# Seven rotating PSUM banks for the up products, an earlier third and fourth pair, and gathers at other steps, in a fused cross-attention and feed-forward kernel

## The chip, the cores and the metric

One core of a Trainium2 chip runs the whole program. The metric is the device time of one execution in microseconds, lower is better. Everything is float32.

## The reference

The input x is 2048 rows of 512 (32 batches of 64), ctx 2048 rows of 128. What is computed, cut down:

```
x = x + tanh(g_xattn) * xattn(layernorm(x), ctx)
x = x + tanh(g_ffn)   * ffn(layernorm(x))

xattn, per batch (C = 64 channels, N = 512, M = 128):
  q = Wq up; k = Wk down; v = Wv down
  attention = softmax(q^T k / sqrt(64))         # 512 x 128
  result = Wskip up + v attention^T

ffn (16 heads of 32, M = 128):
  t = t[:, perm]                                # columns permuted
  t = gelu(t_head @ up_head)                    # 32 -> 128 per head
  t = t @ down_head                             # 128 -> 32 per head
  t = t[:, unperm]
```

## The kernel before, in words

The 2048 rows are 16 **pairs** of two batches (128 rows). Each engine's queue is an order written out by hand in `step(i)` functions, and semaphores tie the engines together; there is no scheduler. The attention stage works on a pair q like this:

- POOL: `layernorm_1(q)` writes `xn` (L287), `normalise(q, b)` multiplies the exponentials of half b by the inverse sums into `pn` (L296), `rstd_1` and `rstd_2` compute the layernorm factors, `layernorm_2(q)` writes `xn2` (L277).
- PE: `keys_values(q)`, `scores(q)` (L379), `probs_transposes(q, b)` (L390), `skip(q)` (L413), `attention(q)` (L421), `turn(q)` (L437), which transposes x1 and its layernorm so that the features come to lie on the partitions.
- DVE: `maximum` (L618), `inverse` (L624), `residual` (L632), statistics, and the copy of the transposed probabilities of half 1 (L194).
- ACT: `exps(q, b)` (L558), the copy of the transposed probabilities of half 0, `store_kqv` (L571), `store_turned` (L549), which copies the turned pair out of PSUM.
- SP: each turned pair goes to a DRAM scratch by two DMAs of 256 KB (L239) in descriptors of 512 bytes.

PE's step i holds transposes(i - 1, 0), scores(i), transposes(i - 1, 1), skip(i - 1), keys_values(i + 2), attention(i - 1), turn(i - 2). Scores(2) stands a step early. The PSUM has eight banks, seen as four `wide` tensors of two banks: `wide[0]` scores, `wide[1]` transposed probabilities, `wide[2]` turned pairs, `wide[3]` keys and values and x1.

The permutation is done by **gathers**: indirect DMAs that POOL issues (L306). The scratch has three parts (pairs 0 to 7, 8 to 11, 12 to 15); each part is gathered by four DMAs, one for each 128 features. `gather(0, t)` moves 128 x 2048 values, the gathers of parts 1 and 2 move 128 x 1024. The four gathers of part 0 stand at the ends of POOL's steps 12, 13, 14 and 15. `gather(1, 0)` and `gather(1, 1)` follow, then step 16 (the second layernorm of pair 15), `gather(1, 2)`, `gather(1, 3)`, `scatter(0)`, `scatter(1)`, the four gathers of part 2, which wait until pair 15 is in the scratch, and the other fourteen scatters (L313), which write the results to their permuted places.

The feed-forward stage has 16 **tiles** (four chunks of 512 rows x four groups of four heads). Tile k: two up units, each of two products of 32 x 128 by 512 columns into the two banks of one `wide` tensor (L463); two gelus on ACT, 128x1024 each, into `hidden` (L593); four down products into one bank (L479); `result(k)` on DVE adds the residual (L656). Which `wide` an up unit takes:

- units 0 to 7: `wide[0]` and `wide[1]` in turn; from unit 8 on the three of `wide[2]`, `wide[0]`, `wide[1]` in turn. A unit waits for the gelu of the unit that had its banks before.
- down tiles take the two banks of `wide[3]` in turn, and down tile k waits for result(k - 2).

PE's order there is: up tile k, down tile k - 1. Up units 0 to 5 and down tiles 0 and 1 are mixed with the last pair's attention and the turns of pairs 14 and 15.

Of the kernel before, what the change touches and what calls it, by code (L numbers as in the profile page):

```python
# [15 lines left out]
def build_block(nc, x, ctx, perm, gates, wkq_in, wvs_in, up, down, out):  # L16
# [28 lines left out]
    with es:  # L45
# [11 lines left out]
        hidden = [sb(f"hidden{k}", [P, 2, CH]) for k in range(4)]  # L57
# [34 lines left out]
        wide = [es.enter_context(nc.psum_tensor(f"wide{b}", [P, 2, 512], F32)) for b in range(4)]  # L92
# [5 lines left out]
        down_bank = [kqv_bank, x1_bank]  # L98
# [70 lines left out]
        UNIT_BANKS = [n % 2 if n < 8 else (2, 0, 1)[(n - 8) % 3] for n in range(2 * TILES)]  # L169

        def wide_of(n):
            return wide[UNIT_BANKS[n]]

# [69 lines left out]
        def _(pool):  # L243
# [73 lines left out]
            def step(i):  # L317
# [12 lines left out]
                if 12 <= i < 12 + NT:  # L330
                    gather(0, i - 12)
# [5 lines left out]
            for i in range(PAIRS):  # L337
                step(i)
            gather(1, 0)
# [13 lines left out]
        def _(pe):  # L353
# [86 lines left out]
            def up_unit(n):  # L440
# [5 lines left out]
                before = [m for m in range(n) if UNIT_BANKS[m] == UNIT_BANKS[n]]  # L446
                if before:

                    pe.wait_ge(s_gelu, before[-1] + 1)
                elif UNIT_BANKS[n] == 0:  # L450
                    pe.wait_ge(s_up, 16)

                    pe.wait_ge(s_exp, 2 * PAIRS)
                elif UNIT_BANKS[n] == 1:
# [3 lines left out]
                else:  # L458

                    pe.wait_ge(s_turn_sb, PAIRS)  # L460
                for e in range(2):
                    rows = slice((2 * j + e) * DH, (2 * j + e + 1) * DH)
                    last = pe.matmul(wide_of(n)[:, e, :], up_sb[rows, t, :], ffn_in[h][rows, t, 1, cols],  # L463
                                     start=True, stop=True)
                last.then_inc(s_upmm, 1)

            def down_tile(k):
                t = k % NT
                pe.wait_ge(s_gelu, 2 * k + 2)
                if k == 0:  # L470
                    pe.wait_ge(s_down_sb, 1)
                elif k == 1:

                    pe.wait_ge(s_x1, PAIRS)
                else:

                    pe.wait_ge(s_res, k - 1)
                for g in range(HPT):
                    last = pe.matmul(down_bank[k % 2][g * DH:(g + 1) * DH, :], down_sb[:, t * HPT + g, :],  # L479
                                     hidden[(2 * k + g // 2) % 4][:, g % 2, :], start=True, stop=True,  # L480
                                     skip_group_check=True)
                last.then_inc(s_downmm, 1)

            def step(i):
                probs_transposes(i - 1, 0)

                if i != 2:
                    scores(2 if i == 1 else i)
# [4 lines left out]
                turn(i - 2)  # L493

# [14 lines left out]
            for i in range(1, PAIRS):  # L509
                step(i)  # L510
# [244 lines left out]
```

## Time and profile before

| | |
|---|---|
| three runs | 145.89, 146.22 (median), 147.46 us |
| the profiled execution | 147.54 us, of which the span on the core is 145.6 us |
| busy: PE, ACT, POOL, DVE | 91%, 73%, 74%, 60% |
| chain that ended last, by engine | POOL 40%, PE 33%, issue 15%, DVE 3%, DMA 2% |
| granted TensorE clock | full in every slice in which PE works |
| DMA | 27.05 MB, mean 186 GB/s |
| scratch writes | 32 of 256 KB, median 2.8 us from issue to landing |

Busy shares are over the whole span; the stages have different limits, so the timelines and the tables by stretch are to be read beside them. "Issue" is time in which an engine waited for nothing that the profile shows. The span begins with the loads, the attention stage lies between about 7 and 104 us, the feed-forward stage between 98 and 140 us, and the rest is the landing of the last scatter.

### The profile page before, as it was taken

What the parts mean: (1) busy time and instruction counts of PE and PEld (TensorE: products, weight loads), DVE (VectorE), ACT (ScalarE), POOL (GpSimd) and SP (SyncE); (2) the same over time, 40 slices, a digit from 0 to 9 for tenths busy, and PEclk for the clock granted to TensorE, in tenths of its full rate; (3) what the DMA queues carried; (4) which work ended last, traced back from release to release, by engine and by line L of the source; (5) the groups of instructions that cost most, each with busy time, mean ns of one, the idle gap of its engine ahead of it and who ended that gap; (6) DMA issues with size and microseconds to landing.
All of it is one profiled execution on the core that took longest, in us unless ns stands there. A gap on an engine that the chain in (4) does not pass through costs nothing.

```text
span 145.6 us, 3026 instructions
## 1 busy us (share of the span) xinstructions
PE 132.6 (91%) x954; PEld 75.1 (52%) x954; DVE 87.8 (60%) x189; ACT 107.0 (73%) x339; POOL 108.2 (74%) x179
## 2 busy tenths in 40 slices
PE   5987995999999999999999999899999999999720
PEld 5766752766766765765765754643442222222100
DVE  1565898478888978778777756573563323322310
ACT  3309657598798798798798797697756988898800
POOL 2445949979979979979979999978775037777750
PEclk9999999999999999999999999999999999999995
DMA  5479897404314315315314369899899918885551
GB/s 118 103 226 361 178 355 281 146 2 144 110 41 144 100 48 146 93 51 146 93 53 144 88 162 334 274 259 329 290 365 251 371 34 273 308 356 216 197 201 38
DMA packets 26927, 27.05 MB, mean 186 GB/s; under 512 B 3552, under 2 KB 22176, under 8 KB 26400
## 3 DMA queue, kind: packets, MB, share of 16 engines
q1 hardware_dynamic: 23536, 14.16, 33.0%
q0 software_dynamic: 3008, 12.58, 25.1%
q8 instruction: 8, 0.13, 0.4%
q10 hardware_dynamic: 368, 0.12, 0.3%
q14 instruction: 7, 0.06, 0.1%
HBM read 14.27 MB, written 12.58 MB: 184 GB/s over the span
## 4 chain that ended last, share of the span: by engine, by line
POOL 40%; PE 33%; issue 15%; DVE 3%; DMA 2%; ACTq 1%; POOLq 1%; ACT 0%
PE wide L463 13%; POOL pn L296 13%; PE wide L479 10%; POOL xn L277 7%; POOL xn L287 7%; POOL rstd L268 4%; POOL rstd L260 3%; DMA wkq_raw<-in_wkq_in 2%; PE wide L379 2%; POOL ffn_in L306 2%; POOL var L264 2%; POOL neg L265 1%; PE wide L437 1%; PE wide L421 1%; ACTq L45 1%
## 5 line engine op out<-in xcount | busy, mean ns | idle before, releaser
L558 ACT ACTIVATE probs<-wide,neg_max 128x128 f32<-128x128 f32 x128 | 45.1, 382 | 7.9 <-DVE neg_max L618 7.9
L296 POOL TENSOR_TENSOR pn<-probs,inv_sum 128x512 f32<-128x512 f32 x32 | 33.2, 1040 | 7.2 <-DVE inv_sum L624 7.1
L593 ACT ACTIVATE hidden<-wide 128x1024 f32<-128x1024 f32 x32 | 31.1, 1022 | 7.1 <-PE wide L463 7.1
L618 DVE TENSOR_REDUCE neg_max<-wide 128x4 f32<-128x512 f32 x32 | 21.8, 685 | 13.6 <-PE wide L379 13.6
L558 ACT ACTIVATION_READ_ACCUMULATOR probs<-wide,neg_max 128x1 f32 x128 | 28.3, 221 | 0.0
L656 DVE TENSOR_TENSOR ffn_in<-wide,ffn_in 128x512 f32<-128x512 f32 x16 | 11.1, 691 | 20.2 <-PE wide L479 20.2
L390 PE MATMUL wide<-ident,pn 128*128 128x128 f32 x128 | 20.3, 282 | 2.1 <-POOL pn L296 1.8
L463 PE MATMUL wide<-ffn_in,up_sb 32*128 32x512 f32 x128 | 20.6, 639 | 0.0
L379 PE MATMUL wide<-kqv,xn 64*128 64x128 f32 x256 | 19.5, 294 | 0.7 <-ACT kqv L571 0.6
L306 POOL DMA_INDIRECT ffn_in<-scratch,out_index x12 | 12.2, 1017 | 9.8 <-DMA scratch<-turned 7.4
L313 POOL DMA_INDIRECT out<-ffn_in,out_index x16 | 15.7, 981 | 4.9 <-issue 4.0
L379 PEld LDWEIGHTS wide<-kqv,xn 64*128 64x128 f32 x256 | 16.4, 196 | 3.5 <-issue 2.7
L479 PE MATMUL wide<-hidden,down_sb 128*32 128x512 f32 x128 | 17.0, 605 | 1.0 <-ACT hidden L593 1.0
L421 PE MATMUL wide<-probs_t,kqv 128*64 128x512 f32 x64 | 17.3, 616 | 0.7 <-DVE probs_t L194 0.6
L549 ACT ACTIVATE turned<-wide 128x1024 f32<-128x1024 f32 x14 | 14.3, 1024 | 4.4 <-PE wide L437 4.4
L390 PEld LDWEIGHTS wide<-ident,pn 128*128 128x128 f32 x128 | 13.8, 140 | 7.0 <-POOL pn L296 5.4
L413 PE MATMUL wide<-xn,wvs 128*128 128x512 f32 x32 | 16.4, 594 | 0.0
L277 POOL TENSOR_SCALAR xn<-x,neg,rstd 128x512 f32<-128x512 f32 x16 | 12.4, 773 | 1.7
L463 PEld LDWEIGHTS wide<-ffn_in,up_sb 32*128 32x128 f32 x128 | 6.6, 183 | 13.5 <-issue 13.5
L437 PEld LDWEIGHTS wide<-ident,x 128*128 128x128 f32 x64 | 6.7, 140 | 13.0 <-issue 10.5
L632 DVE TENSOR_TENSOR x<-x_all,wide 128x512 f32<-128x512 f32 x16 | 10.8, 676 | 4.0 <-PE wide L421 3.7
L194 DVE COPY probs_t<-wide 128x512 f32<-128x512 f32 x18 | 12.3, 683 | 0.9 <-PE wide L390 0.9
(50 smaller groups left out, 169.4 us busy)
## 6 DMA issues: line engine op xcount, KB each, us to landing
scratch<-turned SPq DMA_DIRECT2D x32, 256.0 KB, 2.8
x_all<-in_x SPq DMA_DIRECT2D x2, 1024.0 KB, 10.3
x_all<-in_x SPq DMA_DIRECT2D x4, 256.0 KB, 3.6
x_all<-in_x SPq DMA_DIRECT2D x2, 512.0 KB, 6.7
ctx_all<-in_ctx SPq DMA_DIRECT2D x1, 512.0 KB, 7.8
ctx_all<-in_ctx SPq DMA_DIRECT2D x2, 128.0 KB, 3.0
ctx_all<-in_ctx SPq DMA_DIRECT2D x1, 256.0 KB, 6.4
up_sb<-in_up SPq DMA_DIRECT2D x1, 256.0 KB, 7.1
```

The lines of the kernel that those rows point to most:

```text
L277: pool.tensor_scalar(xn2[q % 2][:, :], x1[q % 3][:, :], neg2[:, q:q + 1], rstd2[:, q:q + 1], ALU.add, ALU.mult).then_inc(s_xn2, 1)
L296: pool.tensor_tensor(pn[q % 2][b][:, :, :], probs[q % 2][b][:, :, :], inv_sum[:, q, b, :].unsqueeze(2).to_broadcast([P, NT, M]), ALU.mult) ...
L313: pool.indirect_dma_start(out, bass.IndirectOffsetOnAxis(ap=out_index[:, c, t:t + 1].bitcast(U32), axis=0), ffn_in[h][:, t, 0, cols], None ...
L379: last = pe.matmul(scores_of(q, b)[:, t * M:(t + 1) * M], xn[q % 4][half_of(b), t * P:(t + 1) * P], kqv[q % 3][half_of(b), 0:M], start=Tru ...
L390: last = pe.transpose(pt_bank[b][:, t * P:(t + 1) * P], pn[q % 2][b][:, t, :], ident[:, :])
L413: pe.matmul(x1_bank, ws_sb, xn[q % 4][:, :], start=True, stop=False, skip_group_check=True).then_inc(s_skip, 1)
L421: last = pe.matmul(x1_bank[half_of(b), :], kqv[q % 3][:, M + b * C:M + (b + 1) * C], probs_t[q % 2][b][:, :], start=False, stop=True, skip ...
L463: last = pe.matmul(wide_of(n)[:, e, :], up_sb[rows, t, :], ffn_in[h][rows, t, 1, cols], start=True, stop=True)
L479: last = pe.matmul(down_bank[k % 2][g * DH:(g + 1) * DH, :], down_sb[:, t * HPT + g, :], hidden[(2 * k + g // 2) % 4][:, g % 2, :], start= ...
L558: last = act.activation(probs[q % 2][b][:, t, :], scores_of(q, b)[:, t * M:(t + 1) * M], ACT.Exp, bias=neg_max[:, q, b, t:t + 1], accum_ou ...
L593: act.activation(hidden[n % 4][:, :, :], wide_of(n)[:, :, :], ACT.Gelu).then_inc(s_gelu, 1)
L618: dve.tensor_reduce(neg_max[:, q, b, :], scores_of(q, b).rearrange("n (t m) -> n t m", t=NT), AX.X, ALU.max, negate=True).then_inc(s_max, 1)
```

## The change

Three things change. `wide` becomes slices of one `psum` tensor of eight banks; names in the profile change with it, the places do not.

**Seven banks.** Up products of tiles 0 to 3 take banks 0 to 3. From tile 4 on each product takes the next of banks 0 to 6, so tile k starts four banks after tile k - 1. Gelus no longer follow the two-bank units: a tile's four banks are covered by gelus of 1, 2 or 3 banks, which stop where the banks wrap. Down tiles have one bank, and down tile k waits for result(k - 1). There are 35 gelus in place of 32.

**Pairs 2 and 3.** ACT does the exponentials of pair 2 before `store_kqv(3)`, and DVE takes ACT's copy of pair 1's transposed probabilities. PE does scores(3) in step 2, after pair 1's transposes, and DVE does pair 3's maxima there.

**Gathers.** gather(0, 0) and gather(0, 1) move to the ends of steps 13 and 14, gather(0, 2) into step 15 behind pair 15's normalisations, gather(0, 3) stays behind step 15.

The last three pieces of the diff are ACT's step, ACT's gelu loop, and the end of DVE's `first_steps`.

```diff
-        UNIT_BANKS = [n % 2 if n < 8 else (2, 0, 1)[(n - 8) % 3] for n in range(2 * TILES)]
+        ROUND = 7
+        FIRST = 4
+        def bank_of(k, g):
+            return g if k < FIRST else (HPT * (k - FIRST + 1) + g) % ROUND
+        GELUS = []
+        for k in range(TILES):
+            sizes = [2, 2] if k < FIRST - 1 else [1, 3]
+            wrap = next((g for g in range(1, HPT) if bank_of(k, g) == 0), HPT)
+            if wrap < HPT:
+                sizes = {1: [1, 3], 2: [2, 2], 3: [1, 2, 1]}[wrap]
+            for n in sizes:
+                GELUS.append((k, sum(m for j, _, m in GELUS if j == k), n))
+        def gelus_until(k, g):
+            return next(n for n, (j, f, m) in enumerate(GELUS) if j == k and f <= g < f + m) + 1
...
                 normalise(i, 1)
+                if i == PAIRS - 1:
+                    gather(0, 2)
                 if has(i - 1):
                     rstd_2(i - 1, i)
                     layernorm_2(i - 1)
...
-                if 12 <= i < 12 + NT:
-                    gather(0, i - 12)
+                if i in (PAIRS - 3, PAIRS - 2):
+                    gather(0, i - PAIRS + 3)
...
             for i in range(PAIRS):
                 step(i)
+            gather(0, 3)
             gather(1, 0)
...
-                before = [m for m in range(n) if UNIT_BANKS[m] == UNIT_BANKS[n]]
-                if before:
-                    pe.wait_ge(s_gelu, before[-1] + 1)
+                banks = [bank_of(k, g) for g in (2 * j, 2 * j + 1)]
+                used = [(m, g) for m in range(k) for g in range(HPT) if bank_of(m, g) in banks]
+                if used:
+                    pe.wait_ge(s_gelu, max(gelus_until(m, g) for m, g in used))
...
             def down_tile(k):
-                pe.wait_ge(s_gelu, 2 * k + 2)
+                pe.wait_ge(s_gelu, gelus_until(k, HPT - 1))
...
-                    pe.wait_ge(s_res, k - 1)
+                    pe.wait_ge(s_res, k)
...
             def step(i):
                 store_turned(act, copy, i - 3)
-                if i >= 2:
+                if i >= 3:
                     store_pt(act, copy, i - 1, 0)
-                store_kqv(i + 1)
+                if i != 2:
+                    store_kqv(i + 1)
                 exps(i, 0)
                 exps(i, 1)
+                if i == 2:
+                    store_kqv(3)
...
-            for n in range(2 * TILES):
-                act.wait_ge(s_upmm, n + 1)
-                if n >= 4:
-                    act.wait_ge(s_downmm, n // 2 - 1)
-                act.activation(hidden[n % 4][:, :, :], wide_of(n)[:, :, :], ACT.Gelu).then_inc(s_gelu, 1)
+            for k, g, n in GELUS:
+                act.wait_ge(s_upmm, 2 * k + (g + n - 1) // 2 + 1)
+                if k >= 2 and g == 0:
+                    act.wait_ge(s_downmm, k - 1)
+                at = bank_of(k, g)
+                act.activation(hidden[k % 2][:, g:g + n, :], psum[:, at:at + n, :], ACT.Gelu).then_inc(s_gelu, 1)
...
             def first_steps():
...
+                store_pt(dve, dve.tensor_copy, 1, 0)
                 store_pt(dve, dve.tensor_copy, 1, 1)
                 inverse(2, 0)
+                inverse(2, 1)
+                maximum(3, 0)
+                maximum(3, 1)
                 x_stats(6)
                 residual(1)
-                inverse(2, 1)
                 x1_stats(1)
```

PE's queue behind attention(0). In the names `pn1_0` is half 0 of an odd pair's probabilities, `xn3` pair 3's input, and a `wide3<-xn` row is a skip product. First as it stands before:

```order
L390 MATMUL wide1<-ident,pn1_0 128x128 x4
L390 MATMUL wide1<-ident,pn1_1 128x128 x4
L413 MATMUL wide3<-xn1,wvs 128x512
L394 MATMUL wide3<-ctx_all,wkq 128x128
L397 MATMUL wide3<-wvs,ctx_all 128x128
L421 MATMUL wide3<-probs_t1_0,kqv1 64x512
L421 MATMUL wide3<-probs_t1_1,kqv1 64x512
L437 MATMUL wide2<-ident,x1_0 128x128 x4
L437 MATMUL wide2<-ident,xn2_0 128x128 x4
L390 MATMUL wide1<-ident,pn0_0 128x128 x4
L379 MATMUL wide0<-kqv0,xn3 128x128 x8
L390 MATMUL wide1<-ident,pn0_1 128x128 x4
```

And the same place in the change:

```order
L409 MATMUL psum<-ident,pn1_0 128x128 x4
L409 MATMUL psum<-ident,pn1_1 128x128 x4
L398 MATMUL psum<-kqv0,xn3 128x128 x8
L432 MATMUL psum<-xn1,wvs 128x512
L413 MATMUL psum<-ctx_all,wkq 128x128
L416 MATMUL psum<-wvs,ctx_all 128x128
L440 MATMUL psum<-probs_t1_0,kqv1 64x512
L440 MATMUL psum<-probs_t1_1,kqv1 64x512
L456 MATMUL psum<-ident,x1_0 128x128 x4
L456 MATMUL psum<-ident,xn2_0 128x128 x4
L409 MATMUL psum<-ident,pn0_0 128x128 x4
L409 MATMUL psum<-ident,pn0_1 128x128 x4
```

Scores(3) has moved from between pair 2's transposes to behind pair 1's.

POOL's queue around pair 15 before, from the gather at the end of step 14 (`pn1_*` is pair 15; `xn2_0` the second layernorm of pair 14):

```order
L306 DMA ffn_in0<-scratch0,out_index 128x2048
L296 TENSOR_TENSOR pn1_0<-probs1_0,inv_sum 128x512
L296 TENSOR_TENSOR pn1_1<-probs1_1,inv_sum 128x512
L264 TENSOR_TENSOR var2<-stats2,eps 128x1
L265 TENSOR_TENSOR neg2<-stats2,minus_one 128x1
L268 TENSOR_TENSOR rstd2<-var2,minus_half 128x1
L277 TENSOR_SCALAR xn2_0<-x1_2,neg2,rstd2 128x512
L306 DMA ffn_in0<-scratch0,out_index 128x2048
L306 DMA ffn_in1<-scratch1,out_index 128x1024 x2
```

And in the change, where the first row is gather(0, 1) and no longer gather(0, 2):

```order
L322 DMA ffn_in0<-scratch0,out_index 128x2048
L312 TENSOR_TENSOR pn1_0<-probs1_0,inv_sum 128x512
L312 TENSOR_TENSOR pn1_1<-probs1_1,inv_sum 128x512
L322 DMA ffn_in0<-scratch0,out_index 128x2048
L280 TENSOR_TENSOR var2<-stats2,eps 128x1
L281 TENSOR_TENSOR neg2<-stats2,minus_one 128x1
L284 TENSOR_TENSOR rstd2<-var2,minus_half 128x1
L293 TENSOR_SCALAR xn2_0<-x1_2,neg2,rstd2 128x512
L322 DMA ffn_in0<-scratch0,out_index 128x2048
L322 DMA ffn_in1<-scratch1,out_index 128x1024 x2
```

Two gathers of part 0 stand behind pair 15's normalisations where one stood, and one of them is ahead of both remaining second layernorms.

## Rows read from the trace of the kernel before

**Rows 1.** Busy time of each engine in one stretch (us, PE, PEld, DVE, ACT, POOL, clock, DMA share, GB/s).

```profile
60.00:70.00 10.00, 10.00 (x74) 6.58 (x70) 8.20 (x19) 8.44 (x38) 8.74 (x17) 1.00 0.37 107
```

**Rows 2.** Timeline, PE, pairs 1 to 3 (start us, us, instruction, count, idle before).

```profile
24.02 0.60 PE L437 MATMUL wide<-ident,xn 128*128 128x128 f32 x4
...
27.30 0.65 PE L390 MATMUL wide<-ident,pn 128*128 128x128 f32 x4
...
31.13 0.60 PE L390 MATMUL wide<-ident,pn 128*128 128x128 f32 x4
```

**Rows 3.** Timeline, POOL and DVE, the same stretch.

```profile
21.77 0.19 POOL L264 TENSOR_TENSOR var<-stats,eps 128x1 f32<-128x1 f32 x1 [1.98 <-DVE stats L642]
...
24.98 0.18 DVE L642 BATCH_NORM_AGGREGATE stats<-bn 128x2 f32<-128x6 f32 x1
...
29.86 1.04 POOL L296 TENSOR_TENSOR pn<-probs,inv_sum 128x512 f32<-128x512 f32 x1 [0.95 <-DVE inv_sum L624]
```

**Rows 4.** Timeline, POOL, steps 12 to 16.

```profile
83.86 1.22 POOL L306 DMA_INDIRECT ffn_in<-scratch,out_index  x1 [0.18 <-issue]
85.12 1.05 POOL L296 TENSOR_TENSOR pn<-probs,inv_sum 128x512 f32<-128x512 f32 x1
...
97.76 1.04 POOL L296 TENSOR_TENSOR pn<-probs,inv_sum 128x512 f32<-128x512 f32 x1 [0.35 <-DVE inv_sum L624]
...
104.54 0.19 POOL L264 TENSOR_TENSOR var<-stats,eps 128x1 f32<-128x1 f32 x1 [0.27 <-DVE stats L642]
...
105.50 0.77 POOL L277 TENSOR_SCALAR xn<-x,neg,rstd 128x512 f32<-128x512 f32 x1
```

**Rows 5.** Timeline, DVE, pair 13's first inverse sums.

```profile
84.47 0.18 DVE L624 RECIPROCAL inv_sum<-sums 128x4 f32<-128x4 f32 x1 [0.38 <-ACT probs L558]
```

**Rows 6.** Chain that ended last (start us, us, what): tile 2, turn(15), tiles 9 and 10.

```profile
106.03 1.07 PE wide L463 x8
107.10 1.02 PE wide L437 x8
...
122.03 1.13 PE wide L463 x8
123.16 1.00 PE wide L479 x8
124.16 1.18 PE wide L463 x8
```

**Rows 7.** Groups of instructions (count, then busy us, mean ns, idle before and its releaser).

```profile
L593 ACT ACTIVATE hidden<-wide 128x1024 f32<-128x1024 f32 x32 | 31.1, 1022 | 7.1 <-PE wide L463 7.1
...
L549 ACT ACTIVATE probs_t<-wide 128x512 f32<-128x512 f32 x14 | 8.3, 592 | 3.5 <-PE wide L390 3.4
```

**Rows 8.** Timeline, ACT and DVE, one tile of the feed-forward stage.

```profile
123.14 1.94 ACT L593 ACTIVATE hidden<-wide 128x1024 f32<-128x1024 f32 x2 [0.24 <-PE wide L463]
...
124.23 0.69 DVE L656 TENSOR_TENSOR ffn_in<-wide,ffn_in 128x512 f32<-128x512 f32 x1 [1.44 <-PE wide L479]
```

**Rows 9.** Busy time by stretch, 100 to 116 us (last column GB/s).

```profile
100.00:104.00 4.00, 3.98 (x19) 1.06 (x18) 1.64 (x3) 1.92 (x3) 3.21 (x4) 1.00 0.87 243
104.00:108.00 4.00, 4.00 (x34) 2.12 (x32) 2.24 (x4) 2.69 (x3) 3.14 (x7) 1.00 0.98 391
108.00:112.00 4.00, 4.00 (x34) 1.11 (x32) 2.51 (x3) 2.85 (x4) 2.76 (x3) 1.00 1.09 292
112.00:116.00 4.00, 4.00 (x32) 1.11 (x32) 1.08 (x3) 3.57 (x5) 0.00 (x0) 1.00 0.95 341
```

**Rows 10.** Issue to landing: the twelve gathers (L306), then the 32 scratch writes (L239).

```profile
DMA to landing us min/median/max: 4.2/6.1/7.7
DMA to landing us min/median/max: 2.3/2.8/8.4
```

**Rows 11.** Timeline, POOL: first of four gathers, last of fourteen scatters.

```profile
118.45 0.99 POOL L306 DMA_INDIRECT ffn_in<-scratch,out_index  x1 [7.08 <-DMA scratch<-turned]
...
140.17 0.97 POOL L313 DMA_INDIRECT out<-ffn_in,out_index  x1 [0.30 <-DVE ffn_in L656]
```

More of the change, by code:

```diff
@@ L56, in build_block @@
         turned = [sb(f"turned{k}", [P, 2, NT, P]) for k in range(3)]
-        hidden = [sb(f"hidden{k}", [P, 2, CH]) for k in range(4)]
+        hidden = [sb(f"hidden{k}", [P, HPT, CH]) for k in range(2)]
         neg_max = sb("neg_max", [P, PAIRS, 2, NT])
@@ L445, in up_unit @@
                     pe.wait_ge(s_rows[h][t], 16)
[L446 to L450 removed]
+                if n == 0:
                     pe.wait_ge(s_up, 16)
+                banks = [bank_of(k, g) for g in (2 * j, 2 * j + 1)]
+                used = [(m, g) for m in range(k) for g in range(HPT) if bank_of(m, g) in banks]
+                if used:
+                    pe.wait_ge(s_gelu, max(gelus_until(m, g) for m, g in used))
+                if k == 0 and j == 0:
                     pe.wait_ge(s_exp, 2 * PAIRS)
[L454 removed]
+                elif k == 0:
                     pe.wait_ge(s_pt_sb[0], PAIRS)
                     pe.wait_ge(s_pt_sb[1], PAIRS)
[L458 removed]
+                elif k == FIRST and j == 0:
                     pe.wait_ge(s_turn_sb, PAIRS)
[L461 to L463 removed]
+                    pe.wait_ge(s_kqv_sb, PAIRS)
+                for g, bank in zip((2 * j, 2 * j + 1), banks):
+                    rows = slice(g * DH, (g + 1) * DH)
+                    last = pe.matmul(psum[:, bank, :], up_sb[rows, t, :], ffn_in[h][rows, t, 1, cols],
                                      start=True, stop=True)
@@ L485, in step @@
                 probs_transposes(i - 1, 0)
-                if i != 2:
-                    scores(2 if i == 1 else i)
+                if i != 3:
+                    scores(i)
                 probs_transposes(i - 1, 1)
@@ L493, in step, with first_steps @@
                 turn(i - 2)
+            def first_steps():
+                probs_transposes(0, 0)
+                scores(2)
+                probs_transposes(0, 1)
+                skip(0)
+                keys_values(3)
+                attention(0)
+                probs_transposes(1, 0)
+                probs_transposes(1, 1)
+                scores(3)
+                skip(1)
+                keys_values(4)
+                attention(1)
+                turn(0)
             warm(2)
@@ L508, in _ @@
             warm(4)
-            for i in range(1, PAIRS):
+            first_steps()
+            for i in range(3, PAIRS):
                 step(i)
```

21 lines of the change are left out of this document (10 added, 11 removed).

## The prediction

> **What bounds the kernel now.** The chain that ended last gives POOL 40% and PE 33% of the span. It runs through POOL from about 20 to 97 us and through PE's up and down products from there to 139 us. A chain only says who released whom, so I read the same stretches engine by engine.
>
> In the attention stage PE does not rest: it is busy 10.00 of 10 us [rows 1], and so in each of the five such stretches between 30 and 80 us. The reader should see in PE's timeline that pair 3's transposes start at 31.13 [rows 2] although POOL had finished their input at 29.86 + 1.04 = 30.90 [rows 3]: PE was still turning pair 1. POOL's 0.95 us of waiting at that place cost nothing.
>
> In the feed-forward stage PE alternates an up tile and a down tile, in turn 1.13 or 1.18 us and 1.00 us [rows 6], so a tile takes 2.13 or 2.18 us, mean 2.155. ACT needs 1.94 us for a tile's two gelus and waits 0.2 for PE [rows 8].
>
> The end is the third thing to read. From 118.45 us on POOL issues four gathers and fourteen scatters, the last at 140.17, with nothing between them but a fixed 0.30 us [rows 11]: 21.72 us for 17 intervals, 1.28 each. The queue begins after 7.08 us of waiting for pair 15's scratch write. POOL was free for the last scatter at 140.17 - 0.30 = 139.87, and the row names DVE's result(15) as what it then waited for: that ended level with POOL's own work. So two chains end level: PE's, and POOL's queue that starts when the pair 15 write lands. A change that shortens one alone gains nothing.
>
> **The change, part by part.**
>
> *Pairs 1 to 3, the start.* ACT runs pair 2's exponentials without waiting for pair 1's transposes; DVE takes that copy. No instruction is added. PE computes scores(3) before skip(1). What does it move? Pair 2's second transposes start at 27.30 behind POOL's normalise(2, 1) [rows 2]. POOL has no wait between 21.77, where it was held 1.98 us for the statistics of x1 of pair 0, and that normalisation; what it waited for there comes from residual(0), which the change leaves alone [rows 3]. So 27.30 stays. From there PE's order is unchanged, since the missing scores(3) had its place before 27.30, and PE is full. The gain at the end of the step is 0. The cost: scores(3) takes some 1.2 us (it stood between 26.1 and 27.3) ahead of turn(0), which ended at 24.02 + 0.60 = 24.62 [rows 2]. Even if all of it came on top, turn(0) would end at 25.8, and the slot that scores(3) has left ahead of 27.30 covers what follows. On DVE a copy and two maxima, some 0.69 us each, 2.07 in all, now stand ahead of residual(1). Its statistics ended at 24.98 + 0.18 = 25.16 [rows 3], so at the latest at 27.23; POOL asks for them when normalise(2, 1) ends, just before 27.30. Price if that cover is gone: what it lacks, one for one, and only until POOL's 0.95 us of waiting is used up. Bounds from rows: -0.95 (that wait counts after all) to +0.1; I take 0.
>
> *Gathers, POOL.* Gather(0, 0) leaves the end of step 12; it cost POOL 0.18 + 1.22 us and 0.04 behind it, and normalise(13, 0) started at 85.12 [rows 4]. Its input was ready at 84.47 + 0.18 = 84.65 [rows 5], so it can start 0.4 us sooner; PE then is ready for it only 0.3 us sooner, when turn(11) ends. The other two gathers ahead of pair 15 move by one step each, so pair 15's second normalisation (97.76) and everything to it comes 0.3 us sooner.
>
> Behind it stands gather(0, 2) now, 1.10 + 0.18 = 1.28 us, ahead of the second layernorms of pairs 14 and 15. Net of the 0.3 us and of the 0.27 us that POOL waited for DVE at 104.54 [rows 4], the last layernorm comes 0.7 us later: it ended at 105.50 + 0.77 = 106.27, now at about 107.0. Turn(15) waits for it; it stood at 107.10 [rows 6]. Without this it would be at 106.8. So the 0.3 us are gone there, and the rest of the stage starts where it did, to within 0.1.
>
> *Gathers, DMA.* A gather of part 0 moves 128 x 2048 x 4 bytes, 1.05 MB. Gather(0, 2) is issued behind pair 15's second normalisation, which ended at 97.76 + 1.04 = 98.80, so now at 98.80 - 0.3 + 0.18 = 98.7: one gather more in the stretch in which (0, 3), the four of part 1 and the writes of pairs 14 and 15 follow. The DMA engines moved 243, 391, 292 and 341 GB/s in the four stretches of 4 us from 100 to 116 [rows 9], 5.07 MB. At 391 throughout it would have been 6.26 MB, so 1.19 MB were free: 0.59 in the first stretch, 0.60 in the last two. The added gather is under way in 100 to 104 and fills that first hole for certain. The remaining 0.46 MB take 0.46 / 0.391 = 1.2 us if nothing else takes them in, and 0 if the later holes do. I take the middle, +0.6 us, on the landing of pair 15's write, which already took the longest, 8.4 us where 2.8 is the median [rows 10]. Bounds: 0, and 1.05 MB at the mean of the four stretches, 317 GB/s, 3.3 us. The Trainium skill, page "DMA: Bandwidth & Descriptors", section "Anatomy of one DMA — SWDGE (gpsimd) path", puts the moving part of such a transfer at bytes over 436 GB/s: by this estimate 0.46 MB are 1.05 us, and the sum would be 0.5 in place of 0.6.
>
> The rows themselves are in time: gathers land 4.2 to 7.7 us after issue [rows 10]. Tile 2 reads (0, 2) at 106.03 - 0.3 = 105.7 [rows 6], 7.0 us after its new issue; at the maximum PE would wait 0.7 us.
>
> *Seven banks.* The second half of an up tile used to wait for a gelu of two banks. Where nothing holds it (tile 2) an up tile takes 1.07 us [rows 6]. Now its fourth product waits for a gelu of one bank, 0.59 us by a copy of that width, against 1.02 for a gelu of two [rows 7], so it is there before the down tile (1.00 us) ends. Period 1.07 + 1.00 = 2.07, which is 0.085 less; over some 11 tiles 0.9 us. The gelu of 128x1536 is not in the trace: 1.02 + (1.02 - 0.59) = 1.45 if linear; 2.04 as two of 1024 at most, and then ACT's 2.6 us a tile would bound, +0.5 a tile. Linear is what two widths show. A tile of 0.59 and 1.45 less the overlap of 0.1 (twice 1.02 against 1.94) is 1.94, as before; the two tiles with three gelus need 2.0. The single down bank adds a wait for result(k - 1): it started 0.07 us after a down tile that ended at 123.16 + 1.00 and takes 0.69 [rows 6, 8], 0.76 in all, under the 1.07 of the up tile between. If that cover went, each 0.1 would cost 0.1 a tile.
>
> **Sum.** PE's chain: 0 (start) + 0.1 (turn) - 0.9 (banks): result(15) at 139.1 in place of 139.87. POOL's: 139.87 + 0.6. The later one decides: +0.6 on the span of 145.65 and on this execution's 147.54. The runs have their median at 146.22, so the forecast is **146.8 us**. The banks' 0.9 us should be seen in PE and then be lost in front of POOL.
>
> **Rivals.**
> - *The start gains.* If the chain's view is right, the 0.95 us at 29.86 shift all that follows: 146.8 - 0.95 = 145.9; with no backlog at DMA either, 145.3. For it: POOL is 40% of the chain. Against: PE's full stretches. 0.10.
> - *The write is not held up.* If DMA engines serve SP's queue in turn with POOL's, more gathers waiting hardly delay the write. Then POOL's queue starts where it did, or a little sooner, and the end follows down to PE's chain at 139.1: 145.4 to 146.2. The same page, section "Queues, rings and completion order", says that each engine goes round the queues that have work, packet by packet. Against it stands that the write took 8.4 us with such gathers waiting [rows 10]. 0.12.
> - *The backlog is not taken in* (the other side). Place: landing of pair 15's write. Each 0.39 MB that finds no hole costs 1 us, up to 3.3: 147.7 to 149.5. It decides from 1.5 us, or 0.57 MB: more than the 0.46 that I leave over, so either part of the first hole must stay empty or the rate fall. For it: the 108 to 116 stretches ran below 391 with work waiting. 0.24.
>
> **Numbers.** The forecast, 0 to +1.4 us, has 0.54. The likeliest is 146.8, its own range 146.2 to 147.6. The range for 8 in 10 is 145.3 to 148.6: below, the start's rival; above, two thirds of the unabsorbed case. A measurement of this kernel can tell about 1% (1.5 us) from no change. Slower by over 1%: the third rival, 0.24. Faster by over 1% needs start and banks to count in full, 0.95 + 0.9: 0.07. Within 1%: 0.69.
>
> **What would show it.** Start: pair 3's first normalisation near 28.95, yet pair 3's transposes on PE still at 31.1. Step 15: POOL's normalisation at 97.5; turn(15) near 107.1 with PE idle before it. Banks: tiles of 2.07 us, gelus of 1536 columns near 1.45. End: POOL's wait for scratch ending later than 118.4, then eighteen issues in a row, the last scatter released by POOL itself and not by DVE. Wrong would be: attention steps shorter from 31 us on; the write landing before 118 us; a wait of PE for the rows of tiles 2 or 3; a down tile waiting for result.

## The result, and the profile after

| | kernel before | changed kernel |
|---|---|---|
| median of four runs | 146.84 us (145.89 to 149.51) | 150.32 us (149.55 to 152.85) |
| the profiled execution | 147.54 us, span 145.6 | 150.18 us, span 148.4 |

The ratio is 1.024, 95% interval 1.014 to 1.035: slower by 3.5 us at the medians, where I had forecast 0.6. With four executions each, a change of under 2% is not excluded. Such a ratio leaves out executions in which a kernel runs well above its own fastest ones; the experiments below show that here these belong to the finding, so beside each ratio I give the mean of all executions of a kernel.

The page of the changed kernel: busy time, then the granted clock by slices.

```profile
PE 134.8 (91%) x954; PEld 77.2 (52%) x954; DVE 87.9 (59%) x190; ACT 106.6 (72%) x340; POOL 107.8 (73%) x179
...
PEclk9999999999999999999999999999999999999985
```

Nothing there explains 2.8 us of span. The timelines do. First TensorE's start, in the kernel before:

```profile
10.09 0.49 PE L394 MATMUL wide<-ctx_all,wkq 128*128 128x128 f32 x2 [0.37 <-ACT kqv L566]
...
11.37 1.16 PE L379 MATMUL wide<-kqv,xn 64*128 64x128 f32 x16 [0.56 <-ACT kqv L571]
```

and in the changed one:

```profile
9.90 0.79 PE L413 MATMUL psum<-ctx_all,wkq 128*128 128x128 f32 x2 [0.37 <-ACT kqv L602]
...
11.69 2.08 PE L398 MATMUL psum<-kqv,xn 64*128 64x128 f32 x16 [0.56 <-ACT kqv L607]
...
16.42 1.06 PE L409 MATMUL psum<-ident,pn 128*128 128x128 f32 x4
17.41 1.21 PE L398 MATMUL psum<-kqv,xn 64*128 64x128 f32 x16
```

Up to here both kernels give TensorE the same instructions. The same scores(1) (sixteen rows of the trace) takes 1.16 us in one and 2.08 us in the other. I read these as TensorE's two levels, 2.4 and 1.2 GHz: further down the same lengthening, 1.06 us for 0.60, stands where the granted clock is 0.70. In the profile before, the upper level begins by 10.1 us; after, between 16.4 and 17.4. The column of the granted clock reads 1.00 in both from 6 to 18 us, so here the level has to be read from durations.

POOL's timeline shows what that costs. `var` at the first of these rows stood at 21.77 before [rows 3]:

```profile
23.96 0.19 POOL L280 TENSOR_TENSOR var<-stats,eps 128x1 f32<-128x1 f32 x1 [2.79 <-DVE stats L682]
...
31.05 1.04 POOL L312 TENSOR_TENSOR pn<-probs,inv_sum 128x512 f32<-128x512 f32 x1
...
98.20 1.03 POOL L312 TENSOR_TENSOR pn<-probs,inv_sum 128x512 f32<-128x512 f32 x1 [0.41 <-DVE inv_sum L664]
99.59 1.04 POOL L312 TENSOR_TENSOR pn<-probs,inv_sum 128x512 f32<-128x512 f32 x1 [0.35 <-DVE inv_sum L664]
100.78 0.98 POOL L322 DMA_INDIRECT ffn_in<-scratch,out_index  x1
...
121.22 0.98 POOL L322 DMA_INDIRECT ffn_in<-scratch,out_index  x1 [7.11 <-DMA scratch<-turned]
...
142.90 0.97 POOL L329 DMA_INDIRECT out<-ffn_in,out_index  x1 [0.30 <-issue]
```

23.96 - 21.77 = 2.19 us late, and what POOL waits for there comes from residual(0), which the change leaves alone. The last scatter is late by 142.90 - 140.17 = 2.73 [rows 11]. So the changed part made 0.54 us, the forecast's 0.6. That agreement is of this one execution; the experiments give the changed part a larger price.

The feed-forward stage in the changed kernel's chain that ended last:

```profile
100.78 7.70 DMA ffn_in<-scratch,out_index
108.48 0.04 issue
108.52 1.14 PE psum L485 x8
109.66 1.02 PE psum L456 x8
...
113.84 1.07 PE psum L485 x8
114.91 1.02 PE psum L500 x8
...
120.13 1.24 PE psum L485 x8
121.37 1.00 PE psum L500 x8
```

Tile 2's up products now wait for gather(0, 2), which took 7.70 us. The timeline row says for how long, and the groups of ACT say what the gelus of three widths take:

```profile
108.52 1.14 PE L485 MATMUL psum<-ffn_in,up_sb 32*128 32x512 f32 x8 [0.67 <-DMA ffn_in<-scratch,out_index]
```

```profile
L633 ACT ACTIVATE hidden<-psum 128x1536 f32<-128x1536 f32 x9 | 13.0, 1445 | 0.0
L633 ACT ACTIVATE hidden<-psum 128x1024 f32<-128x1024 f32 x12 | 11.8, 1021 | 4.5 <-PE psum L485 4.5
L633 ACT ACTIVATE hidden<-psum 128x512 f32<-128x512 f32 x13 | 7.8, 598 | 2.8 <-PE psum L485 2.0
```

### The profile page after: what moved, and what is told of

It is laid out like the page before. It is cut to its first block, busy times and chain, and to the rows that moved or that the text cites. A ratio compares the mean times of both kernels' runs of the same rounds, so it can differ in the third digit from the quotient of the medians.

```text
span 148.4 us, 3015 instructions
## 1 busy us (share of the span) xinstructions
PE 134.8 (91%) x954; PEld 77.2 (52%) x954; DVE 87.9 (59%) x190; ACT 106.6 (72%) x340; POOL 107.8 (73%) x179
## 4 chain that ended last, share of the span: by engine, by line
POOL 43%; PE 27%; issue 17%; DMA 5%; DVE 3%; POOLq 1%; ACT 0%
POOL pn L312 11%; POOL out L329 9%; POOL xn L293 6%; PE psum L485 6%; POOL xn L303 6%; PE psum L500 5%; DMA ffn_in<-scratch,out_index 5%; PE psum L376 4%; POOL rstd L284 4%; PE psum L398 4%; POOL rstd L276 2%; PE psum L413 2%; POOL var L280 1%; PE psum L409 1%; PE psum L440 1%
## 5 line engine op out<-in xcount | busy, mean ns | idle before, releaser
L594 ACT ACTIVATE probs<-psum,neg_max 128x128 f32<-128x128 f32 x128 | 45.0, 379 | 7.8 <-DVE neg_max L658 7.8
L633 ACT ACTIVATE hidden<-psum 128x512 f32<-128x512 f32 (+2 forms) x34 | 31.3, 972 | 7.3 <-PE psum L485 6.5
L658 DVE TENSOR_REDUCE neg_max<-psum 128x4 f32<-128x512 f32 x32 | 21.7, 683 | 12.3 <-PE psum L398 12.3
L594 ACT ACTIVATION_READ_ACCUMULATOR probs<-psum,neg_max 128x1 f32 x128 | 27.8, 217 | 0.0
L409 PE MATMUL psum<-ident,pn 128*128 128x128 f32 x128 | 20.6, 285 | 2.1 <-POOL pn L312 2.0
L398 PE MATMUL psum<-kqv,xn 64*128 64x128 f32 x256 | 20.5, 304 | 0.7 <-ACT kqv L607 0.6
L485 PE MATMUL psum<-ffn_in,up_sb 32*128 32x512 f32 x128 | 19.9, 639 | 0.7 <-DMA ffn_in<-scratch,out_index 0.7
L398 PEld LDWEIGHTS psum<-kqv,xn 64*128 64x128 f32 x256 | 17.3, 205 | 3.8 <-issue 3.5
L500 PE MATMUL psum<-hidden,down_sb 128*32 128x512 f32 x128 | 17.0, 605 | 1.0 <-ACT hidden L633 1.0
L440 PE MATMUL psum<-probs_t,kqv 128*64 128x512 f32 x64 | 17.3, 617 | 0.1
## 6 DMA issues: line engine op xcount, KB each, us to landing
x_all<-in_x SPq DMA_DIRECT2D x2, 1024.0 KB, 10.1
```

Of the source, the lines that this page charges most:

```text
L398: last = pe.matmul(scores_of(q, b)[:, t * M:(t + 1) * M], xn[q % 4][half_of(b), t * P:(t + 1) * P], kqv[q % 3][half_of(b), 0:M], start=Tru ...
L409: last = pe.transpose(pt_bank[b][:, t * P:(t + 1) * P], pn[q % 2][b][:, t, :], ident[:, :])
L440: last = pe.matmul(x1_bank[half_of(b), :], kqv[q % 3][:, M + b * C:M + (b + 1) * C], probs_t[q % 2][b][:, :], start=False, stop=True, skip ...
L485: last = pe.matmul(psum[:, bank, :], up_sb[rows, t, :], ffn_in[h][rows, t, 1, cols], start=True, stop=True)
L500: last = pe.matmul(down_bank[g * DH:(g + 1) * DH, :], down_sb[:, t * HPT + g, :], hidden[k % 2][:, g, :], start=True, stop=True, skip_grou ...
L594: last = act.activation(probs[q % 2][b][:, t, :], scores_of(q, b)[:, t * M:(t + 1) * M], ACT.Exp, bias=neg_max[:, q, b, t:t + 1], accum_ou ...
```

## Experiments

### Both kernels again, and two parts alone

The first question is whether the late clock belongs to the change. Both kernels ran again on one chip, with the gather moves alone and the seven banks alone.

> The kernel before, unchanged. Theory 1 (the 2.2 us by which the changed kernel was already late at its 22nd us come from TensorE staying at its lower clock until 17 us, where the first trace had it up at 10 us, and any execution of any kernel here can get either): single executions lie in two groups about 2 us apart, 146 and 148 us, and the spans listed for them too; scores of pair 1 last 1.16 us in some traces, 2.08 in others. Theory 2 (the change itself brings it): all executions near 146 us and scores of pair 1 at 1.16 us.

> The changed kernel, unchanged. Theory 1: executions in two groups, about 146.8 and 149 us, and the ratio to the kernel before falls to 1.004 +- 0.01 (the +0.6 us of the pair 15 write). Theory 2: again 1.02 or more, scores of pair 1 at 2.08 us.

> The kernel before with the gathers moved as in the change, nothing else. If the write of pair 15 lands later through the added megabyte: POOL's first gather of part 2 starts 0.4 to 0.8 us later against pair 2's second transposes than before (91.15 us behind them then), the last scatter likewise, time +0.6 us at equal clock. PE waits up to 0.7 us for the rows of tile 2. If not (rival): within 0.1 of before.

> The kernel before with the seven banks alone. Two chains end level before, so: result(15) 0.8 to 0.9 us earlier against pair 2's second transposes (111.87 us behind them before), the last scatter not earlier (within 0.1), time 0 at equal clock. Rival (the feed-forward stage decides alone): last scatter and time -0.8 us.

| | ratio to before (95%) | mean of all, number | range |
|---|---|---|---|
| kernel before, beside them | - | 147.3, 36 | 145.6 to 150.9 |
| kernel before again | 1.000 (0.996 to 1.003) | 147.9, 13 | 145.9 to 150.5 |
| changed again | 1.004 (0.999 to 1.008) | 149.2, 12 | 146.4 to 152.9 |
| gathers alone | 1.008 (1.005 to 1.012) | 148.7, 13 | 147.0 to 151.5 |
| banks alone | 0.998 (0.993 to 1.003) | 147.7, 12 | 145.5 to 150.3 |

The unchanged kernel's own repeat had the late start, and POOL's `var` row came 2.06 us late in it (23.83 - 21.77), as in the changed kernel. Its timeline:

```profile
23.83 0.19 POOL L264 TENSOR_TENSOR var<-stats,eps 128x1 f32<-128x1 f32 x1 [2.73 <-DVE stats L642]
...
11.69 2.08 PE L379 MATMUL wide<-kqv,xn 64*128 64x128 f32 x16 [0.56 <-ACT kqv L571]
...
16.42 0.99 PE L390 MATMUL wide<-ident,pn 128*128 128x128 f32 x4
17.33 1.16 PE L379 MATMUL wide<-kqv,xn 64*128 64x128 f32 x16
```

The changed kernel's repeat had an early one, with scores(1) at 10.51 in 1.16 us. So either kernel can have either start. All 120 executions of the kernel before in this study fall into two groups: 78 from 145.5 to 147.6, 42 from 149.2 to 150.9. That the upper group is the one with the late start is an inference: of this kernel one profile lies in each group, at 147.54 and 149.52. The groups' means, 146.5 and 149.7, are 3.2 us apart, more than the 2.19.

To compare profiles without their starts I take the time from this `var` row to the start of the last scatter. It is 118.40 us in the first profile of the kernel before and 118.32 in its repeat, and 118.94 in the first profile of the changed kernel.

The changed repeat, with its early start, still spans 147.4 us: 120.99 from the `var` row on. Its TensorE timeline shows a second thing:

```profile
103.73 1.06 PE L500 MATMUL psum<-hidden,down_sb 128*32 128x512 f32 x8
106.62 1.77 PE L485 MATMUL psum<-ffn_in,up_sb 32*128 32x512 f32 x8 [1.82 <-DMA ffn_in<-scratch,out_index]
108.33 1.11 PE L456 MATMUL psum<-ident,x 128*128 128x128 f32 x4
109.24 1.06 PE L456 MATMUL psum<-ident,xn 128*128 128x128 f32 x4
110.23 1.13 PE L500 MATMUL psum<-hidden,down_sb 128*32 128x512 f32 x8
111.28 1.14 PE L485 MATMUL psum<-ffn_in,up_sb 32*128 32x512 f32 x8
```

Tile 2 waits 1.82 us for its rows, and behind the wait the same products run at the lower level: tile 3 follows tile 2 by 111.28 - 106.62 = 4.66 us, against 3.18 in the first changed profile (111.70 - 108.52). The table by stretch shows the granted clock at 0.87 and 0.70 there:

```profile
104.00:108.00 4.00, 2.18 (x16) 0.31 (x8) 1.67 (x2) 0.60 (x1) 3.38 (x7) 0.87 0.90 339
108.00:112.00 4.00, 4.00 (x28) 2.08 (x24) 1.67 (x2) 1.94 (x2) 1.47 (x2) 0.70 1.04 394
```

The gathers alone show it too: a wait of 1.75 us, up products in 1.66 us behind it, and 121.41 us from the `var` row on. The banks alone have neither, and their last scatter came sooner, 117.90 us behind the `var` row, released by a result and not by POOL's own queue:

```profile
141.76 0.97 POOL L329 DMA_INDIRECT out<-ffn_in,out_index  x1 [0.53 <-DVE ffn_in L673]
```

That is 0.4 to 0.5 us that I had expected to be lost there, in one profile; the ratio of the times, 0.998, is too coarse to show it.

### A filled start

In the rows above TensorE rests for 0.37 and 0.56 us at 9.5 and 11.1 us. Two more warming products, whose results nobody reads, go into these gaps:

```diff
             values(0)
+            warm(1)
             keys_values(1)
+            warm(1)
             scores(1)
```

> The kernel before with two more warming products on TensorE, one ahead of keys_values(1) and one ahead of scores(1), in the two gaps of 0.37 and 0.56 us in which it waited for ScalarE. In the repeated run of the kernel before the first products ran at the lower of the two clock levels until 16.4 us (scores(1) took 2.08 us), in the first profile until 10 us (1.16 us). Theory A (the gaps are what keeps the clock at its lower level in some executions): scores(1) takes 1.16 us in the profile, and the spans near 147.6, 9 of 36 so far, are gone; median about 0.3 to 0.9 below that of the kernel before beside it. Theory B (the level has nothing to do with these gaps): a quarter to a half of the executions stay near 147.6 and the rest move by 0 to +0.4 us.

> The changed kernel with the same two warming products. Theory G (tile 2's gather now stands too late: it lands 8 to 9 us after issue, TensorE waits 0.7 to 1.8 us for it and its clock may fall behind the wait): the spread of several us stays, 1.0 to 3 us over the filled kernel before at the median, tile 2's up products wait for the gather in the profile. Theory S (only the start differed between the first two profiles): the two filled kernels stand 0.6 us apart, and the spread is that of the kernel before.

> The changed kernel with the same two warming products and its gathers put back at the ends of steps 12 to 15. Theory G: no wait at tile 2, no fall of the clock there, spread as in the filled kernel before, time within 0.3 us of it or up to 0.5 below (the banks' 0.9 us on TensorE are lost in front of POOL's queue). Theory S: as far from the filled kernel before as the changed one less 0.6 us, and no sign of a difference in the spread.

Repeats, the first of them on another chip:

> The kernel before with the two warming products once more, as the base for the other three. Theory A (the gaps kept the clock down): no span near 147.6 or above; spans between 143.8 and 146.0, with the clock's rise somewhere between 6 and 10.5 us. If the absence in the first six executions was luck, one in four should lie near 147.6 now.

> Base of the other two on the same chip: the kernel before with the two warming products. Mean 146.7 to 147.3, no execution over 148.2.

> The changed kernel with the two warming products. From the parts measured with a filled start (moved gathers +2.1, start and banks -0.5): mean 1.4 to 1.8 us over before_filled_third. If only my forecast's terms counted: +0.6. Tile 2 waits 0.7 to 1.8 us in the profile; last scatter held by POOL itself or by result(15) within 0.4 us of it.

| with filled start | mean of all, number | range |
|---|---|---|
| kernel before (three series) | 147.0, 24 | 145.7 to 147.9 |
| changed (two series) | 148.2, 12 | 146.6 to 150.8 |
| changed, gathers put back | 146.5, 6 | 145.6 to 147.4 |

None of 24 executions of the filled kernel before was above 147.9, where the plain one had 42 of 120 above 149. In the profiles of all fourteen filled variants and repeats, TensorE reaches the upper level by 11 us. Theory A holds for the late executions, but its lower median did not come: the ratios to the plain one's lower group were 1.003 to 1.004. With the start made equal the change costs 148.2 - 147.0 = 1.2 us, with a standard error of some 0.4; my forecast for its parts was 0.6, which this pair alone does not exclude. Putting the gathers back turns that into -0.5 (six executions).

From the `var` row to the last scatter the three filled profiles of the kernel before have 118.30 to 118.61 us, the two of the changed kernel 119.27 and 119.29, and the one with the gathers put back 118.00. So without a fall of the clock the change costs 0.9 here, and with it 2.6, by the repeat above.

The changed kernel's second filled profile has a wait of 1.6 us at tile 2, whose rows came 8.65 us after issue by its chain, and no fall of the clock:

```profile
105.41 1.14 PE L485 MATMUL psum<-ffn_in,up_sb 32*128 32x512 f32 x8 [1.61 <-DMA ffn_in<-scratch,out_index]
106.48 0.66 PE L456 MATMUL psum<-ident,x 128*128 128x128 f32 x4
```

### What the gathers cost, and where

All with the filled start. First the moved gathers alone, twice; then with only gather(0, 2) moved, to its place behind pair 15's normalisations:

> The two warming products and the moved gathers alone: gather(0, 0) and (0, 1) a step later, (0, 2) in step 15 behind pair 15's normalisations. Theory G (the moved gathers are the cost of the change, the banks give about half a microsecond of it back): 0.8 to 2 us over the filled kernel before at the median; tile 2's up products wait 0.7 to 1.8 us for their gather, which lands 8 to 9 us after issue; in some executions the clock falls behind the wait and the span grows by 1.5 us more. Theory P (my forecast's reading, only pair 15's write is late): +0.6, with no wait over 0.7.

> The moved gathers with the two warming products once more. If its first mean, 149.1, was no accident of one chip, it lies between 148.5 and 149.7 again, 1.5 to 2.5 over the 147.0 of the filled kernel before; tile 2 waits 1.5 to 1.9 us.

> The two warming products, gather(0, 0) and (0, 1) where the kernel before has them, only gather(0, 2) moved behind pair 15's normalisations. Theory L (the crowd on DMA counts: two large gathers a step late and the third behind them): gather (0, 2) finds DMA nearly empty, lands 6 to 7 us after issue, tile 2 waits 0 to 0.3 us, time within 0.5 us of the filled kernel before. Rival I (the issue time counts, whatever lies ahead): it lands 8 to 9 us after issue as in the changed kernel, wait 1 to 1.8 us, and the time is that of the moved gathers.

```diff
+                if i == PAIRS - 1:
+                    gather(0, 2)
...
-                if 12 <= i < 12 + NT:
-                    gather(0, i - 12)
+                if i in (12, 13, 15):
+                    gather(0, {12: 0, 13: 1, 15: 3}[i])
```

The moved gathers have a mean of 149.1 us (12 executions), 2.1 over the filled kernel before, with a standard error of some 0.25. Their two profiles, each of the shortest execution of its series, have 119.60 and 119.08 us from the `var` row on, 1.2 and 0.7 over the base's mean of 118.40, with waits of 1.55 and 1.01 us at tile 2 and no fall of the clock. With only (0, 2) late the mean is 148.6 (6). Its profile, at 118.88 us, is near theory L: the gather was issued at 98.88 us and landed 7.1 us later, just as tile 2's first weights were to be loaded (PEld is TensorE's weight load):

```profile
104.86 1.06 PE L481 MATMUL wide<-hidden,down_sb 128*32 128x512 f32 x8
106.00 1.14 PE L465 MATMUL wide<-ffn_in,up_sb 32*128 32x512 f32 x8
106.00 0.31 PEld L465 LDWEIGHTS wide<-ffn_in,up_sb 32*128 32x128 f32 x8 [0.98 <-DMA ffn_in<-scratch,out_index]
```

So the rows were the last thing that tile 2 needed, and a later landing would have been a wait. The profiled execution was the shortest of its six, and their mean, 1.6 over the base, is not what L expected. What made the others longer no trace shows. That (0, 2) alone carries most of the price is measured; through what, for that variant, stays open.

Next, is it pair 15's write and POOL's queue, as I forecast? Three scatters leave that queue:

```diff
-            scatter(0)
-            scatter(1)
+            for k in range(5):
+                scatter(k)
             for t in range(NT):
                 gather(2, t)
-            for k in range(2, TILES):
+            for k in range(5, TILES):
```

> The moved gathers with scatters 2, 3 and 4 issued ahead of part 2's gathers. Theory K (the late landing of pair 15's write and the queue of POOL behind it are the cost, as I forecast): the mean falls by 0.6 to 1.5 us against gathers_filled_again. Theory R (TensorE's wait for tile 2's rows has made its chain as late as POOL's): the last scatters wait for results and the mean falls by less than 0.4.

The mean is 149.5 (11 executions): nothing was won. The last scatters wait for results:

```profile
139.75 0.97 POOL L313 DMA_INDIRECT out<-ffn_in,out_index  x1 [1.10 <-DVE ffn_in L661]
141.84 0.97 POOL L313 DMA_INDIRECT out<-ffn_in,out_index  x1 [1.12 <-DVE ffn_in L661]
```

Without this edit the last scatter had already waited for a result, 0.77 and 0.53 us in the two profiles of the moved gathers. So TensorE's chain ended behind POOL's queue, and theory K falls. Then the fall of the clock, by filling TensorE's wait at tile 2. The products write to the bank of pair 15's x1, and wait until DVE has read it; a first form without that wait gave no result, since nothing kept the two engines apart on that bank.

```diff
             down_tile(0)
+            pe.wait_ge(s_x1, PAIRS)
+            for _ in range(5):
+                pe.matmul(x1_bank[:, 0:P], ident[:, :], ident[:, :], start=True, stop=True)
             up_unit(4)
```

> Moved gathers and warming products, and five products of the identity (128 columns, 1.3 us in all at the full clock) on TensorE between down tile 0 and tile 2's up products, where it waits for the gather; they write to the bank that held x1 of pair 15, behind its residual. Theory F (the clock's fall behind that wait is a good part of the cost): mean 0.5 to 1 us below the 149.1 of gathers_filled, and up(3) follows tile 2's start by 3.1 us. Theory R (the rows' lateness is the cost with or without the clock): mean within 0.3 us of 149.1.

```profile
105.64 1.38 PE L529 MATMUL wide<-ident 128*128 128x128 f32 x10
107.22 1.14 PE L466 MATMUL wide<-ffn_in,up_sb 32*128 32x512 f32 x8 [0.19 <-DMA ffn_in<-scratch,out_index]
```

The mean is 148.0 (12 executions), 1.1 below the same kernel without the five products, though the rows came no sooner: tile 2 started 2.57 us behind down tile 0, against 2.61 and 2.07 without them. From the `var` row on it has 119.55 us, 1.15 over the base and about what the profiles without a fall had. So about half of the gathers' 2.1 us goes with the filling of the wait, and about 1.0 is the wait itself and what follows. That the first half is work at the lower level is the likely reading, not a shown one: no profile with the filled start has the fall, and the two series without the products were profiled in their shortest executions. It was another chip, but those two series, on two chips, lie at 149.1 and 149.0.

### Early scatters and early gathers

> Seven banks alone, the two warming products, and scatters 2, 3 and 4 issued ahead of part 2's gathers, in the 7 us in which POOL waits for pair 15's scratch write. Theory Q (POOL's queue of 18 issues at 1.28 us, counted from the landing of that write, hides what the banks save): the queue is 3 shorter, so the end follows TensorE: last scatter held by result(15), 0.6 to 1.2 us below the filled kernel before, down tiles and up tiles in 2.07 us. Rival D (DMA is full in that stretch): the three scatters' 0.79 MB delay the write by up to 2 us, the queue starts near 120.5 and the gain is 0.3 us or less.

> Seven banks, early scatters, the two warming products and the gathers where they stood. First mean 146.5, no execution over 147.2, against 147.6 for all executions of the kernel before. If that holds: again no execution over 147.5 and a mean of 146.2 to 146.9. If the gain was chance: 147 or more, with single executions near 149.5.

> Seven banks, the two warming products, scatters 2 to 4 ahead of part 2's gathers, and the gathers of part 0 a step earlier than before (ends of steps 11 to 14). Theory W (gathers early take load off DMA from 98 to 118 us): pair 15's write lands 1 to 2 us sooner relative to its normalisation, no gather waits behind the last normalisations, the layernorms of pairs 14 and 15 come 1 us sooner and with them turn(15); time 0 to 0.8 us below the same kernel with the old places. Rival: TensorE is full there, so nothing moves, and each gather that lies in a full step of POOL costs 0.3 us or less; equal within 0.3.

Seven banks with the early scatters, and the gathers where they stood before, have a mean of 146.6 (16 executions, 145.4 to 147.2): 0.4 below the filled kernel before, 1.0 below the plain one's mean of 147.6, most of it because no execution starts late. Against the plain one's lower group the ratios are 1.002 and 0.999, no difference. Its mean is level with the 146.5 (6) of the changed kernel with its gathers put back, and it is faster than either kernel only in the mean. In both its profiles the last scatter waits 1.12 us for DVE's result and comes 117.89 us behind the `var` row. The banks without early scatters had 117.90 and 118.00, so the early scatters made POOL's queue shorter, as theory Q said, and won nothing that the runs show.

With gathers a step earlier than before, the mean is 148.4 (6), and the profile has 119.30 us from the `var` row on, 1.4 more. Here the gather stands between pair 11's and pair 12's normalisations, and pair 15's second one, at 97.38 us in the repeat of the variant without it, comes at 99.25:

```profile
79.56 1.22 POOL L322 DMA_INDIRECT ffn_in<-scratch,out_index  x1 [0.22 <-DMA scratch<-turned]
80.81 1.05 POOL L312 TENSOR_TENSOR pn<-probs,inv_sum 128x512 f32<-128x512 f32 x1
...
99.25 1.04 POOL L312 TENSOR_TENSOR pn<-probs,inv_sum 128x512 f32<-128x512 f32 x1 [0.35 <-DVE inv_sum L643]
```

Of the 1.87 us between them 0.45 is a later start (scores(1) began at 11.53 against 11.08). The other 1.4 is about one gather's time on POOL (1.22 + 0.18). An added one was not absorbed by POOL's waits; theory W falls.

## Why the prediction was wrong

- **"So 27.30 stays", the start.** Right on what the edit does: pair 3's first normalisation came 1.0 us sooner against the rest (31.05 - 29.86 = 1.19, where all else is 2.19 late), and its transposes on TensorE stood at 33.31, 2.18 after the 31.13 of before [rows 2]. The step that failed is under it: that the first 22 us are the same because the code is. Of the 2.73 us by which the last scatter moved, 2.19 lay here. The unchanged kernel had 2.06 of it in its profiled repeat and, by the times, something like it in 42 of 120 executions. All four first runs of the changed kernel exceeded 149.5, one of four before; the 3.5 us between the medians carry that draw as well as the change.
- **Gathers on POOL.** Right: pair 15's normalisation came at 99.59 - 97.76 = 1.83, so 0.36 sooner against the 2.19; the forecast had 0.3. The last second layernorm began at 108.24, 0.55 later against 105.50 [rows 4], where I had 0.7. Turn(15) followed tile 2, whose wait it now stands behind.
- **"The rows themselves are in time", gathers on DMA.** This is the second failed step, and the one that belongs to the change. I took issue to landing from the gathers of before, 4.2 to 7.7 us [rows 10], although the change itself crowds them. In the changed kernel's repeat DMA moved 157 GB/s from 88 to 92 us, where 274 were moved before. From 100 to 104 its busy share is 1.09, where it was 0.87 [rows 9] (the table by stretch; its last two columns are DMA's busy share and GB/s):

```profile
88.00:92.00 4.00, 3.47 (x27) 2.10 (x28) 2.46 (x7) 3.85 (x16) 3.78 (x6) 1.00 0.62 157
92.00:96.00 4.00, 3.96 (x30) 2.15 (x26) 2.74 (x5) 2.77 (x16) 3.30 (x5) 1.00 1.04 332
96.00:100.00 4.00, 3.90 (x20) 1.73 (x18) 2.23 (x6) 3.52 (x5) 3.37 (x7) 1.00 0.93 321
100.00:104.00 4.00, 4.00 (x28) 1.68 (x28) 1.72 (x4) 2.37 (x3) 3.21 (x4) 1.00 1.09 306
```

  Its twelve gathers, issue to landing:

```profile
DMA to landing us min/median/max: 4.2/7.4/8.9
```

  A gather takes up to 8.9 us there. The wait is 1.55 to 1.82 us in six of the eight profiles with all gathers moved and nothing put into the wait (0.67 and 1.01 in the others), not at most 0.7; I even named a wait for these rows as what would show me wrong. Behind the waits of 1.75 and 1.82 the next tile came 1.5 us later still, at the lower clock, and the forecast has no term for that. In its sum the wait stood at 0; the moved gathers alone cost 2.1 us in the mean.
- **DMA and pair 15's write.** Right in the first profile: POOL's wait ended 121.22 - 118.45 - 2.19 = 0.58 later, forecast 0.6, and eighteen issues followed in a row, the last released by POOL itself. That the size fits so well is luck. From the `var` row to the first of part 2's gathers the five profiles of the kernel before, plain and filled, have 95.99 to 96.93 us and the four of the changed kernel 97.26 to 97.76, 1.2 later at the means. The slowest scratch write took 10.9 us, 8.4 before [rows 10]. The rival that an SP write is not held up falls. The Trainium skill's page "DMA: Bandwidth & Descriptors", section "Queues, rings and completion order", says that engines go round the queues; no row here shows the order within an engine, and this write took 10.9 us all the same. As the cause of the changed kernel's cost the write does not hold: in three of its four profiles the last scatter waited for a result (0.34, 0.39 and 1.12 us), and with the gathers alone moved, taking three scatters out of the queue won nothing.
- **"So two chains end level."** They did in the profile that I read. In three of the five profiles of the kernel before, the last scatter waited 0.67 to 0.96 us for DVE's result, where POOL's own fixed time is 0.30, so TensorE's chain ended last. What is saved or lost on TensorE then reaches the end, the banks' gain as well as tile 2's wait, and my sum let only POOL's queue decide.
- **Seven banks.** The mechanism right, the size off: I had 0.085 us a tile, 0.9 in all. In the filled pair the up tiles 3 to 15 start from 109.06 to 134.89 without and from 108.40 to 133.81 with them, 25.83 and 25.41 us for twelve tiles: 0.035 a tile, 0.4 in all. Most up tiles took 1.07 as forecast, but those behind a wrap 1.24, longer than the 1.18 of before. The gelu of 1536 columns took 1445 ns, forecast 1.45 us. That the gain would be lost in front of POOL's queue did not come: without the moved gathers the last scatter came 0.3 to 0.7 us sooner behind the `var` row (117.90 and 118.00, against 118.30 to 118.61), with the scatters where they stood.

## What to carry to other kernels

Before a sum is made from one profile against another, compare the durations of instructions that no edit has touched, TensorE's first products above all; if they differ, the executions differ and not the kernels, and enough executions of each, all of them counted, have to stand side by side. A short idle gap of TensorE has two prices, its length and the work behind it at the lower clock, and a few spare products in the gap can take the second away. A transfer's time from issue to landing is no constant of its kind: when a change moves transfers together, work out what each finds in front of it.

## What the runs showed that was not expected

- TensorE's rise to the upper level came in three places in profiles of the plain start: by 8.5, by 10.1, and at 16 to 17 us. With products in the two gaps of 0.37 and 0.56 us no execution of 24 was in the upper group. In those profiles the rise lies between 5.4 and 11 us, in some of them ahead of both gaps, so its place still varies. The Trainium skill, page "TensorE: Matmul & The Clock Gate", section "What's actually happening", says that the number of slow products at a kernel's start differs from run to run, and that this costs under 1% of a typical span. The trace agrees on the first; here the late rise costs 2.19 of 145.6 us, 1.5%.
- The clock fell behind waits of 1.75 and 1.82 us and did not behind waits of 1.01, 1.55, 1.60, 1.61 and 1.67 us (one profile each). The fall cost 1.5 us up to the next tile and 1.7 to 1.8 up to the last scatter. The first two are profiles with the plain start and the other five with the filled one, so the length of the wait is not the only difference between them.
- Moving POOL's gathers cost 1.6 us one way (the third alone, later) and 1.8 us the other (all four, a step earlier), by the means. Their places before were the best of those tried.
